# Four context buffers in place of two, between attention and the third stage of a vision tower

**Profile.** How to read it: one execution, slowest core, us unless ns; L and a number is a source line. 1 busy time by engine, 2 the same in 40 slices (tenths; PEclk the granted TensorE clock), 3 DMA queues, 4 the chain that set the end, 5 groups by cost and what they waited for, 6 DMA issues and landing times.

```text
span 564.6 us, 12210 instructions
## 1 busy us (share of the span) xinstructions
PE 511.0 (91%) x4366; PEld 458.0 (81%) x4366; DVE 392.6 (70%) x931; ACT 255.1 (45%) x550; POOL 246.3 (44%) x215
## 2 busy tenths in 40 slices
PE   1699999997699989689879999999999999999897
PEld 1699999997356556478767799999999999999775
DVE  2488888886578757649974695958677695956353
ACT  2533544542477675135445763533435263633232
POOL 3334233245699774112243646455444446461000
PEclk9789999999899989979968999999999999999999
DMA  7407657649967766944001252212223222200054
GB/s 197 151 30 139 112 131 137 119 79 135 117 117 117 114 93 88 75 141 132 1 15 53 81 176 75 77 74 74 78 84 125 84 74 74 74 0 1 11 150 129
DMA packets 138854, 52.73 MB, mean 93 GB/s; under 512 B 111544, under 2 KB 133308, under 8 KB 138812
## 3 DMA queue, kind: packets, MB, share of 16 engines
q1 hardware_dynamic: 138812, 52.17, 42.1%
HBM read 38.01 MB, written 14.14 MB: 92 GB/s over the span
## 4 chain that ended last, share of the span: by engine, by line
PE 60%; DVE 13%; SPq 11%; DMA 7%; ACT 3%; issue 3%; POOL 2%; DVEq 0%; ACTq 0%
PE bank L1364 18%; PE bank L1351 17%; PE bank L425 6%; DMA xraw<-in_x 4%; SPq L205 4%; SPq L261 3%; PE bank L1503 3%; PE bank L413 3%; PE bank L1250 3%; PE bank L404 2%; PE bank L740 2%; DMA cN<-c_scratch 2%; POOL Kbd L227 2%; SPq L198 1%; DVE pT_lo L503 1%
## 5 line engine op out<-in xcount | busy, mean ns | idle before, releaser
L1351 PE MATMUL bank<-xin_hi,w_hi 128*128 128x324 f32 (+1 forms) x256 | 76.4, 298 | 0.3 <-ACT hidden L1389 0.2
L1351 PE MATMUL bank<-xin_lo,w_hi 128*128 128x324 f32 (+1 forms) x256 | 76.6, 299 | 0.0
L1351 PE MATMUL bank<-xin_hi,w_lo 128*128 128x324 f32 (+1 forms) x256 | 76.1, 297 | 0.0
L1364 PE MATMUL bank<-hidden_hi,w_lo 128*128 128x324 f32 (+1 forms) x256 | 75.7, 296 | 0.0
L1364 PE MATMUL bank<-hidden_hi,w_hi 128*128 128x324 f32 (+1 forms) x256 | 75.6, 295 | 0.0
L1364 PE MATMUL bank<-hidden_lo,w_hi 128*128 128x324 f32 (+1 forms) x256 | 75.5, 295 | 0.0
L227 POOL TENSOR_TENSOR Kbd<-mk,Kc 128x1152 f32<-128x1152 f32 x32 | 67.8, 2149 | 15.4 <-ACT Kc L693 13.4
L1438 DVE TENSOR_TENSOR hidden_lo<-hidden,hidden_hi 128x252 fp32r<-128x252 f32 (+1 forms) x128 | 74.1, 580 | 0.0
L1404 POOL TENSOR_TENSOR w_lo<-w2s,w_hi 128x256 fp32r<-128x256 f32 x64 | 53.6, 846 | 45.4 <-ACT w_hi L1385 45.2
L1389 ACT ACTIVATE hidden<-bank 128x252 f32<-128x252 f32 (+1 forms) x128 | 52.7, 412 | 43.0 <-DVE hidden_lo L1438 29.3
L1398 POOL TENSOR_TENSOR w_lo<-w1s,w_hi 128x512 fp32r<-128x512 f32 x28 | 45.0, 1640 | 48.3 <-ACT w_hi L1376 48.3
(11 more groups left out here) (153 smaller groups left out, 1257.2 us busy)
## 6 DMA issues: line engine op xcount, KB each, us to landing
w1s<-in_L_ffn_w SPq DMA_DIRECT2D x8, 1024.0 KB, 4.9
w2s<-in_L_ffn_w SPq DMA_DIRECT2D x8, 1024.0 KB, 5.4
xraw<-in_x SPq DMA_DIRECT2D x30, 216.0 KB
v_scratch<-vs SPq DMA_DIRECT2D x11, 216.0 KB
q_scratch<-qs SPq DMA_DIRECT2D x22, 108.0 KB, 4.2
k_scratch<-ks SPq DMA_DIRECT2D x22, 108.0 KB, 5.6
cN<-c_scratch SPq DMA_DIRECT2D x11, 216.0 KB
qst<-q_scratch SPq DMA_DIRECT2D x8, 288.0 KB, 4.7
```

Of the source, the lines that this page charges most:

```text
L1351: last = nc.tensor.matmul(bank[i % 4][:, 0:HS[n]], w1p[a][:, k, m * P:(m + 1) * P], xp[b][:, k, OFF[n]:OFF[n] + HS[n]], start=(k == 0 and ...
L1364: last = nc.tensor.matmul(bank[4 + 2 * n + f][:, 0:HS[n]], w2p[a][:, m, f * P:(f + 1) * P], hp[b][:, m, OFF[n]:OFF[n] + HS[n]], start=(m = ...
```

**Starting point.**

| what | before |
|---|---|
| median of 3 runs | 568.5 us (567.63 to 570.16) |
| the profiled execution's own time | 566.43 us |
| its span in the trace | 564.6 us |
| TensorE busy | 511.0 us (91%) |
| VectorE busy | 392.6 us (70%) |
| granted TensorE clock, mean of the span | 0.961 |
| granted clock from 220 to 235, 235 to 250, 250 to 265 us | 1.00, 0.66, 1.00 |

**Task.**

```python
h = _L0_tok_ref(x, L0_tok_W, L0_tok_b)          # 64 images -> 36 patches each, 256 features
h = h + _L0_attn_ref(_layernorm(h), ...)        # 16 heads, softmax(QK)V, @ wo + bo, residual, layernorm
h = h + _L0_ffn_ref(_layernorm(h), ...)         # 8 experts, each takes its top 9 tokens per image
```

**Patch.** There are four buffers for contexts, and a unit's buffer is its number modulo four. SyncE issues the loads of units 0 and 1 in attention's last step but one, as before, and now the loads of units 2 and 3 in attention's last step, ahead of the store of the seventh block. In the third stage the load of unit i + 4 waits until unit i has been transposed; the store of the last block is issued behind the load of unit 5, and of the first expert's two weight loads the first is issued one round of that loop later, the second in the same round.

```diff
+CB = 4
@@
-        cN = [sb(top, f"cN{k}", [TT, 2, D]) for k in range(2)]
-        s_c_in = [sem("ctx_in0"), sem("ctx_in1")]
+        cN = [sb(top, f"cN{k}", [TT, 2, D]) for k in range(CB)]
+        s_c_in = [sem(f"ctx_in{k}") for k in range(CB)]
@@ load_contexts
-            par, last = i % 2, min((i * UB + UB - 1) // AB, AU - 1)
+            last = min((i * UB + UB - 1) // AB, AU - 1)
...
-            sp.dma_start(cN[par][:], src).then_inc(s_c_in[par], 16)
+            sp.dma_start(cN[i % CB][:], src).then_inc(s_c_in[i % CB], 16)
@@ attend, sync
-                    if isinstance(i, int) and i == AU - 2:
-                        load_contexts(sp, 0)
-                        load_contexts(sp, 1)
+                    if isinstance(i, int) and i >= AU - 2:
+                        load_contexts(sp, 2 * (i - AU + 2))
+                        load_contexts(sp, 2 * (i - AU + 2) + 1)
                     store_contexts(sp, cs, i - 1)
@@ mix, turn_context
-                pe.wait_ge(s_c_in[i % 2], (i // 2 + 1) * 16)
+                pe.wait_ge(s_c_in[i % CB], (i // CB + 1) * 16)
...
-                                                   cN[i % 2][:, u, h * P:(h + 1) * P], ident[0:TT, 0:TT])
+                                                   cN[i % CB][:, u, h * P:(h + 1) * P], ident[0:TT, 0:TT])
@@ mix, sync
-                for i in range(NU - 2):
+                for i in range(NU - 3):
                     sp.wait_ge(s_cT, i + 1)
-                    load_contexts(sp, i + 2)
-                    if i == 0:
+                    if i + CB < NU:
+                        load_contexts(sp, i + CB)
+                    if i == 1:
                         store_contexts(sp, attend_contexts, AU - 1)
-                    if i == 2:
+                    if i == 3:
                         sp.dma_start(w1s[:], w1[0].rearrange("(k p) n -> p k n", p=P)).then_inc(s_w1, 16)
                     if i == 6:
                         sp.dma_start(w2s[:], w2[0].rearrange("(k p) n -> p k n", p=P)).then_inc(s_w2, 16)
```

More of the change, by code:

```diff
@@ L803, in build @@
         s_sts, s_spt = [sem("weights_stored0"), sem("weights_stored1")], [sem("spt_in0"), sem("spt_in1")]
-        spt = [c[:].rearrange("p u e -> p (u e)")[:, 0:4 * TT].rearrange("p (u t) -> p u t", u=2) for c in cN]
+        spt = [c[:].rearrange("p u e -> p (u e)")[:, 0:4 * TT].rearrange("p (u t) -> p u t", u=2) for c in cN[0:2]]
         SPTs = [sb(top, f"SPTs{k}", [TT, 2, 2 * TT]) for k in range(2)]
```

**Outcome.** The changed kernel takes 560.64 us (median of 4 runs, 557.80 to 561.91) beside 569.33 us for the kernel before (4 runs, 567.63 to 570.29). The medians differ by 8.7 us. The profiled execution took 561.85 us, with a span of 560.0 us and a mean granted clock of 0.975.

The account below looks back on a forecast made before the run. The prediction took context transfers, delayed in the issue queue, to set the end where the change acts, with VectorE pacing the third stage: 568.5 - 7.3 = 561.2 us; it predicted 561.3 us, range 559.3 to 565.0 us.

Parts of the forecast that it names:

- The issue order makes the wait: SyncE's queue: loads of units 2 and 3, issued at 231.01 and 236.55 us behind block stores, cause TensorE's waits.
- TensorE's two waits: Before projecting unit 2, TensorE waits 1.91 us for unit 2's contexts and 5.04 us for unit 3's; both were to go.
- The size, 7.3 us: Third stage: nearly all of VectorE's 7.31 us idle time before unit 2 should come off the kernel's end.
- the gain travels to the end: From unit 2 on the stage runs in VectorE's rhythm and the experts follow, so nearly all 7.3 us reach the end.
- One unit every 4.26 us and no gap afterwards: Third stage: VectorE carries it at one unit per 4.26 us, without a gap after its 7.31 us idle time.
- The opposing case: Loads 4 to 6, behind the seventh and last stores, bring back a wait; 5 us or more returned, leaving 567 us.
- some 3 us were forecast for each: Seventh store moves back some 3 us, the last about as little; costless, as units reading them come six to nine later.

**Why the prediction was right.**

The forecast was 561.3 us, in a range of 559.3 to 565.0 us; 560.64 us was measured. The main cause: unit 3's load of contexts was issued behind the stores of the last two attention blocks, TensorE waited for it before it projected unit 2, and VectorE, which sets the pace of the third stage, idled 7.31 us for that projection. The change issues the loads of units 2 and 3 ahead of those two stores. VectorE's idle time before unit 2 is 0 in the trace after, and the kernel takes 560.64 us in place of 569.33 us.

- "The issue order makes the wait" was right, and is shown from both sides. With the two loads moved among the stores and the buffers left at two, the kernel took 562.60 us beside 568.18 us. With four buffers and the old order it took 567.90 us beside 568.18 us. The order is the cause; the two more buffers let two loads be issued together without waiting for a transposition. The kernel with two buffers also leaves the loads of the expert weights in their old places, so it is not their move that gained. Whether the two more buffers bring anything beyond the moved loads, the intervals do not tell apart (0.9857, 0.9808 to 0.9906, with them; 0.9872, 0.9812 to 0.9931, without).
- The prediction named both loads and gave TensorE's two waits, 1.91 us for unit 2 and 5.04 us for unit 3. It is the second that counts. With unit 2's load early and unit 3's put back behind the last store, the kernel took 567.86 us beside 568.18 us, with 5.53 us of idle time on VectorE, and unit 3 was transposed at 241.67 us as before (241.66 us). Unit 3's load held unit 2 through TensorE's program order, in which unit 3's transposition stands ahead of unit 2's projection: with the old loads and stores, and unit 3 transposed behind unit 2's projection, the kernel took 562.76 us beside 568.18 us.
- The size, 7.3 us, was read off the right engine. It was VectorE's gap that mattered and not the 6.95 us of TensorE's two waits, which agree with it by chance: from unit 3's landing to VectorE the path was longer than it is now. TensorE took 6.1 us from the start of unit 3's transposition (241.66 us) to the end of unit 2's projection (247.8 us), and 3.2 us after the change (237.69 to 240.86 us). So about 2.9 us of the 7.31 were TensorE working at the lower clock after its own wait (granted clock 0.66 from 235 to 250 us, and 1.00 after the change). The prediction did not name this term, but it lies inside the gap that it took as the price.
- That the gain travels to the end was right: from the stage's first unit to the experts' first matmul the time falls from 89.4 to 81.1 us. "One unit every 4.26 us and no gap afterwards" holds only up to unit 7: the starts of units 8, 9 and 10 follow 4.7, 7.0 and 7.3 us behind the unit ahead of them in the trace before, and 4.7, 7.0 and 6.8 us in the trace after. The forecast of 7.3 us less lies inside the interval of 5.4 to 10.9 us; the medians differ by 1.4 us more. The traces show 1.0 us more than the gap in that stretch, 0.6 us of it a shorter wait of VectorE for TensorE ahead of the last unit (1.45 us, before 2.04 us). Whether this belongs to the change, two single executions do not settle.
- The opposing case, that the seventh and the last store would hold up the loads of units 4 to 6 and give back 5 us, did not come about (by the prediction's own sum it would have been 566.2 us, and not the 567 us that it gives): in the trace after, TensorE waits for no load of contexts in the third stage. The stores moved back by about 3 and 1.5 us, counted from the sixth block's store (some 3 us were forecast for each), and nothing waited for them. With the loads moved and only two buffers a remnant of this case shows: 1.72 us of idle time one unit later, when TensorE waits for unit 4's contexts.

**What to carry to other kernels.**

Where one engine issues stores and loads in program order, a load that is ready to go still waits for the issue of every store ahead of it, and for that store's data where they are not ready; here another buffer changed nothing until the order did. Ask of a wait in the consumer which unit's data it waits for and whose work stands behind it: here unit 2's projection waited for unit 3's data, and either queue, SyncE's or TensorE's, could be reordered to end it. Size the gain on the engine that paces the stage, and look behind a long wait of TensorE for work that ran at the lower clock: here that was about 2.9 of 7.31 us.

**What the runs showed of the hardware.**

What the issue of a load took depended on what was issued ahead of it. In the kernel before, one load's issue took 2.38 us right behind a block's store, whose two transfers are 2,304 pieces of 64 bytes each by the kernel's shapes, and 0.29 us in the median of all eleven; in the changed kernel a pair of loads behind such a store took 2.85 us. The Trainium skill, "DMA: Bandwidth & Descriptors", section "Queues, rings and completion order", says that each DMA engine consumes a queue's descriptors in ring order. No run here shows that order by itself: in the eight waits of TensorE for a unit's contexts in these traces, TensorE went on 5.0 to 5.3 us after the load's issue, and with two stores directly ahead of the load (4.98 to 5.03 us) no later than with one (5.07 to 5.27 us). The late issue is enough to account for the late landing.

TensorE's clock fell behind its waits. In the kernel before it had waited 5.04 us and then took 1.92 us for four matmuls that take 1.03 us at the full clock, so it ran at the 1.2 GHz level in place of 2.4 GHz; the mean granted clock from 235 to 250 us was 0.66. With the loads moved and two buffers there were two shorter waits, of 1.56 and 2.04 us. The four transpositions behind the first took 0.59 us, those behind the second 0.98 us, where 0.53 us is usual:

```profile
238.19 0.59 PE L898 MATMUL bank<-mk,cN 108*128 108x108 f32 x4 [1.56 <-DMA cN<-c_scratch]
...
241.22 0.53 PE L1210 MATMUL bank<-mk,x1b 108*128 108x108 f32 x4
243.78 0.98 PE L898 MATMUL bank<-mk,cN 108*128 108x108 f32 x4 [2.04 <-DMA cN<-c_scratch]
244.56 1.92 PE L908 MATMUL bank<-wo_s,cT 128*108 128x256 f32 x4
...
247.10 1.03 PE L908 MATMUL bank<-wo_s,cT 128*108 128x256 f32 x4
```

The Trainium skill, "TensorE: Matmul & The Clock Gate", Part 1, says that the clock is gated to half when TensorE has been idle and comes back once it has been busy. These rows agree: 1.92 us behind the second wait, and 1.03 us for the same four matmuls from 247.10 us on.
